# Gated linear attention between two expert layers: scores in 32-row tiles and a new order of work

### What does this kernel compute?

```python
x = x + 0.5 * ffn(layernorm(x))          # mixture of 8 experts, top 2, capacity 2048
x = x + attn(layernorm(x))               # the part that is rewritten
x = x + 0.5 * ffn(layernorm(x))          # the same experts again

def attn(x):                             # B = 8, L = 1024, D = 256, 16 heads of 16
    q, k, v = (heads(x @ W.T + b) for W, b in ((Wq, bq), (Wk, bk), (Wv, bv)))
    scores = einsum('bhqd,bhkd->bhqk', q, k) * causal * gamma ** position_of_query
    return unheads(einsum('bhqk,bhkd->bhqd', scores, v)) @ Wo.T + bo

def ffn(x):                              # tokens = x as (8192, 256)
    logits = tokens @ wg                 # top 2 of softmax(logits), normalised to sum 1
    h = gelu(einsum('ecd,edf->ecf', dispatched, w_gate))
    return gates * einsum('ecf,efd->ecd', h, w_down)[their slots]
```

### What was edited?

The attention is rewritten, and both its neighbours follow:

- Scores: a head pair needs 32 rows. The queries lie in `qx` with the even and the odd head of each pair apart; a product now has 32 rows, 128 keys and 256 columns (2 heads by 128 tokens), and four such products, one for each 32-row group, write to the four banks `ps_w[0..3]`. A chunk takes 24 of them. The queries are spread once a block, by 8 DMAs.
- Banks: all four hold scores at the start of a slot; then bank 0 takes values, bank 1 keys by token and the result, banks 2 and 3 the projections.
- State: `ps_st` accumulates over a batch row in PSUM; DVE only multiplies it by `head_mask`.
- Values go with their bias straight from PSUM into `vx` (DVE); keys by token are copied by ACT; DVE takes two of four score banks and ACT two, which POOL masks.
- The normalisation into `xn` goes from DVE to ACT. The rows behind the attention are stored as they are, with mean and rstd in the table's columns; the second expert layer subtracts and multiplies after its gather, on DVE, as the first does. The router takes centred weights `wgc`. The residual is loaded a second time (`xr`).
- Order: slot j holds scores of chunk j, outputs and result of chunk j-1, keys and values of chunk j+1. Loads and stores move from POOL's queue to SP's.

The core of the diff:

```diff
-            def scores(t, b, s):
-                pe.wait_ge(qd_in[t % 2], 16 * HH * (2 * b + t // 2 + 1))
-                pos = slice(t * CH, (t + 1) * CH)
-                for g in range(4):
-                    bank = take(f"s{t}{g}", b)
-                    k, hs = g // 2, slice(4 * (g % 2), 4 * (g % 2) + 4)
-                    last = three(nc, ps_w[bank][:], kh[s][:, k, pos], kl[s][:, k, pos],
-                                 qd[t % 2][:, 0, k, hs, :], qd[t % 2][:, 1, k, hs, :], True, True)
-                    last.then_inc(full[bank], 1)
+            def scores(r, j, first):
+                q, b, s, t = place(r, j)
+                pe.wait_ge(vx_ready, q + 1)
+                pe.wait_ge(kd_ready, q + 1)
+                if not first:
+                    pe.wait_ge(x2_ready, q)
...
                 pos = slice(t * CH, (t + 1) * CH)
                 for k in range(KD):
+                    for n, (keys_of, part) in enumerate(((kh, 0), (kl, 0), (kh, 1))):
+                        for g in range(NSUB):
+                            rows = slice(32 * g, 32 * g + 32)
+                            last = nc.tensor.matmul(ps_w[g][:, k * 2 * CH:(k + 1) * 2 * CH], keys_of[s][rows, k, pos],
+                                                    qx[s][rows, part, k, :, pos], start=(n == 0), stop=(n == 2),
+                                                    skip_group_check=True)
+                last.then_inc(s_done, 1)
...
+            def slot(r, j, first=False):                       # TensorE
+                q, b, s, t = place(r, j)
+                nxt = (j + 1) // TPB % 2
+                scores(r, j, first)
+                if not first:
...
+                    outputs(r, j - 1)
+                pe.wait_ge(ss_dve, 2 * q + 2)
...
+                keys_by_token(nxt, (j + 1) % TPB, (j + 1) % NV)
+                values(nxt, (j + 1) % TPB)
+                if t == 0:
+                    pe.wait_ge(xtl_ready, b + 2)
                     for k in range(KD):
+                        pe.wait_ge(ss_act, 2 * q + k + 1)
+                        queries(1 - s, k)
+                if t in (1, 2):
+                    pe.wait_ge(ss_act, 2 * q + t)
+                    keys(1 - s, t - 1)
+                if not first:
+                    result(q - 1, (j - 1) % 2)
+                    if j <= NR - 1:
+                        running_state(j - 1)
...
+            def outputs(r, i):
+                q, b, s, t = place(r, i)
+                pe.wait_ge(ss_dve, 2 * q + 2)
+                pe.wait_ge(masked, 2 * q + 2)
                 if i > 0:
+                    pe.wait_ge(st_ready, (NR - 1) * r + i)
...
+            def running_state(r, i):                           # DVE
+                dve.wait_ge(st_done, (NR - 1) * r + i + 1)
+                nc.vector.tensor_tensor(state[i % 2][:], ps_st[:], c["head_mask"][:].unsqueeze(1).to_broadcast([P, KD, P]),
+                                        ALU.mult).then_inc(st_ready, 1)
...
-                    if i == 0:
-                        nc.vector.tensor_tensor(state[0][:], ps_st[:], mask, ALU.mult).then_inc(st_added, 1)
-                    else:
-                        ch.link(nc.vector.tensor_tensor(fresh[:], ps_st[:], mask, ALU.mult))
-                        nc.vector.tensor_tensor(state[i % 2][:], fresh[:], state[(i - 1) % 2][:],
-                                                ALU.add).then_inc(st_added, 1)
...
+            def projected(ch, r, i):
+                q, b, s, t = place(r, i)
+                dve.wait_ge(y_done, q + 1)
...
+                nc.vector.tensor_tensor(x2[s][:, t, :], ps_w[1][:, 0:D], xr[s][:, t, :], ALU.add).then_inc(x2_ready, 1)
+                dve.wait_ge(x2_ready, q + 2)
+                ch.link(nc.vector.bn_stats(stats3[:], x2[s][:, t, :]))
+                step_past(dve, c["passed"])
+                last = nc.vector.bn_aggr(mv3b[:, t, :], stats3[:])
...
+            def slot(ch, r, j, first=False):                   # DVE
+                q, b, s, t = place(r, j)
+                if t == 1:
+                    roots_in(ch, b + 2)
+                if j >= 2 and not first:
+                    running_state(r, j - 2)
+                scores(q, j % 2)
+                if t == 0:
+                    turned(b + 1, 1 - s)
+                if not first:
+                    heads(q - 1, (j - 1) % 2)
+                values(q + 1, (j + 1) % NV)
+                if t == 0:
+                    queries(b + 1, 1 - s)
+                if t == 1:
+                    low_queries(b + 1, 1 - s)
+                if not first:
+                    projected(ch, r, j - 1)
+                if t == 2:
+                    statistics_in(1 - s, turns(r, j // TPB + 3))
+                if t == 3:
+                    variances_in(ch, 1 - s, turns(r, j // TPB + 3))
+                    logits_out(b - 1)
...
+            def expand_queries(b, s):                          # SP
+                sp.wait_ge(ql_ready, b + 1)
+                for h in range(HH):
+                    rows = slice(h * HD, (h + 1) * HD)
+                    sp.dma_start(qx[s][rows, :, :, h % 2, :].bitcast(F32), q2[rows].bitcast(F32)).then_inc(qx_in[s], 16)
...
-            if table is None:
-                norm(0, GATHERS)
+            norm(0, GATHERS)
```

More of the change, by code:

```diff
@@ L849, in ps, with several @@
             return ctx.enter_context(nc.psum_tensor(f"a_{name}", shape, F32))
-        def pair(name, shape, dt=F32):
-            return [sb(f"{name}{i}", shape, dt) for i in range(2)]
+        def several(n, name, shape, dt=F32):
+            return [sb(f"{name}{i}", shape, dt) for i in range(n)]
+        NR = S // CH
+        NSUB = 4
+        NV = 4
         w_hi, w_lo = c["w_hi"], c["w_lo"]
         bq_c, bk_c = sb("bq_c", [P, KD]), sb("bk_c", [P, KD])
-        bkv_r = sb("bkv_r", [P, 2 * D])
@@ new lines, in attention @@
+        kh, kl = several(2, "kh", [P, KD, BLK], F32R), several(2, "kl", [P, KD, BLK], F32R)
+        ss = several(2, "ss", [P, NSUB, KD, 2, CH])
+        kd = several(NV, "kd", [P, D])
+        vx = several(NV, "vx", [P, H // 2, 4, HD])
+        oth, otl = several(2, "oth", [P, KD, CH], F32R), several(2, "otl", [P, KD, CH], F32R)
+        state = several(2, "state", [P, KD, P])
+        stats2, mv2, sd2, rs2, nm2 = (sb(n, [P, TPB] + d) for n, d in (("st2", [6]), ("mv2", [2]), ("sd2", []),
+                                                                       ("rs2", []), ("nm2", [])))
@@ L874, in attention @@
+        stats3, mv3b, mv3, sd3 = sb("st3", [P, 6]), sb("mv3b", [P, TPB, 2]), sb("mv3", [P, NT, 2]), sb("sd3", [P, NT])
         ps_t = ps("ps_t", [P, KD, BLK])
-        ps_w = [ps(f"ps_w{i}", [P, BLK]) for i in range(NW)]
-        ps_o = ps("ps_o", [P, KD, CH])
+        ps_w = [ps(f"ps_w{i}", [P, BLK]) for i in range(NSUB)]
+        ps_o = ps("ps_o", [P, 4, CH])
         ps_st = ps("ps_st", [P, KD, P])
-        b_in, chain = sem("b_in"), sem("chain")
-        x_in, x2_out = [sem(f"x_in{i}") for i in range(2)], [sem(f"x2_out{i}") for i in range(2)]
@@ L881, in attention @@
[L881 to L887, removed]
@@ L896, in attention @@
-        tv = table[:, 0:D].rearrange("(b i p) d -> b p i d", i=TPB, p=P)
[L897 to L938, removed]
@@ new lines, in attention @@
+        b_in, zeroed, chain = sem("b_in"), sem("zeroed"), sem("chain")
+        x_in, xr_in, x2_out, qx_in = ([sem(f"{n}{i}") for i in range(2)] for n in ("x_in", "xr_in", "x2_out", "qx_in"))
+        ve2, sd2_ready, rs2_ready, xn_ready = sem("ve2"), sem("sd2_s"), sem("rs2_s"), sem("xn_s")
+        x_turned, xth_ready, xtl_ready = sem("x_turned"), sem("xth_s"), sem("xtl_s")
+        q_done, q_taken, qh_ready, ql_ready = sem("q_done"), sem("q_taken"), sem("qh_s"), sem("ql_s")
+        k_done, kt_ready, kh_ready, kl_ready = sem("k_done"), sem("kt_s"), sem("kh_s"), sem("kl_s")
@@ new lines, in _ @@
+            for b in range(2):
+                load_x(b, b)
+            with nc.allow_non_contiguous_dma(reason="two columns of biases"):
+                sp.dma_start(bq_c[:], bq.rearrange("(k p) -> p k", p=P)).then_inc(b_in, 16)
+                sp.dma_start(bk_c[:], bk.rearrange("(k p) -> p k", p=P)).then_inc(b_in, 16)
+            sp.dma_start(bv_r[:], bv.unsqueeze(0).to_broadcast([P, D])).then_inc(b_in, 16)
+            sp.dma_start(bo_r[:], bo.unsqueeze(0).to_broadcast([P, D])).then_inc(b_in, 16)
@@ new lines, in _ @@
+            for b in range(2):
+                load_residual(b, b)
+            for b in range(2):
+                sp.wait_ge(xn_ready, 2 * (b + 1))
+                load_x(b + 2, b)
+            sp.wait_ge(zeroed, 1)
+            expand_queries(0, 0)
+            sp.wait_ge(zeroed, 2)
+            with sp.Fori(0, B) as r:
+                for j in range(1, NR + 1):
+                    slot(r, j)
+            for s in range(2):
+                sp.wait_ge(x2_out[s], 32 * (B + 1))
+                sp.wait_ge(x_in[s], 16 * (B + 2))
@@ L1008, in _, with low_keys, masked_scores @@
```

(205 more changed lines are left out.)

467 lines of the change are left out of this document (152 added, 315 removed).

### What does the profiler show before the change?

How to read it: one execution, slowest core, us unless ns; L and a number is a source line. 1 busy time by engine, 2 the same in 40 slices (tenths; PEclk the granted TensorE clock), 3 DMA queues, 4 the chain that set the end, 5 groups by cost and what they waited for, 6 DMA issues and landing times. The chain is left out here.

```text
span 2380.3 us, 42393 instructions
## 1 busy us (share of the span) xinstructions
PE 2168.9 (91%) x15551; PEld 1885.5 (79%) x15553; DVE 1457.7 (61%) x3098; ACT 794.9 (33%) x1509; POOL 1174.1 (49%) x1149
## 2 busy tenths in 40 slices
PE   5389999999999984999999999739999999999997
PEld 4278989989999973777777777528999998999986
DVE  6756566565665654676776777684545545555554
ACT  4423233232332331333333333342323323323332
POOL 5266666666666663343333433315445444444444
PEclk8789999999999996999999999879999999999998
DMA  8723332433342332232232222332423333233333
GB/s 266 119 66 60 67 79 46 83 79 47 80 80 47 80 45 62 54 81 73 61 86 53 79 74 61 91 23 72 80 47 83 61 66 78 46 80 80 45 79 44
DMA packets 154660, 172.77 MB, mean 73 GB/s; under 512 B 41056, under 2 KB 134496, under 8 KB 154464
## 3 DMA queue, kind: packets, MB, share of 16 engines
q0 software_dynamic: 61760, 97.21, 22.2%
q1 hardware_dynamic: 91888, 64.60, 10.9%
q10 hardware_dynamic: 976, 10.50, 1.4%
HBM read 103.73 MB, written 62.20 MB: 70 GB/s over the span
## 5 line engine op out<-in xcount | busy, mean ns | idle before, releaser
L678 ACT ACTIVATE f_gelu<-f_ps_up 128x512 f32<-128x512 f32 x514 | 307.3, 598 | 974.9 <-PE f_ps_up L71 974.9
L723 DVE CAST f_gh<-f_gelu 128x512 fp32r<-128x512 f32 x514 | 239.0, 465 | 616.9 <-ACT f_gelu L678 613.6
L69 PE MATMUL f_ps_out<-f_wdh,f_gh 128*128 128x256 f32 x2048 | 575.3, 281 | 4.5 <-DVE f_gl L64 4.4
L70 PE MATMUL f_ps_out<-f_wdh,f_gl 128*128 128x256 f32 x2048 | 572.2, 279 | 0.0
L71 PE MATMUL f_ps_out<-f_wdl,f_gh 128*128 128x256 f32 x2048 | 570.8, 279 | 0.0
L69 PE MATMUL f_ps_up<-f_xh,f_wgh 128*128 128x512 f32 x1028 | 412.9, 402 | 6.0 <-DVE f_xl L64 6.0
L69 PEld LDWEIGHTS f_ps_out<-f_wdh,f_gh 128*128 128x128 f32 x2048 | 385.9, 188 | 34.1 <-DVE f_gl L64 12.1
L71 PE MATMUL f_ps_up<-f_xl,f_wgh 128*128 128x512 f32 x1028 | 408.4, 397 | 0.0
L70 PE MATMUL f_ps_up<-f_xh,f_wgl 128*128 128x512 f32 x1028 | 408.3, 397 | 0.0
L70 PEld LDWEIGHTS f_ps_out<-f_wdh,f_gl 128*128 128x128 f32 x2048 | 384.9, 188 | 22.9
L71 PEld LDWEIGHTS f_ps_out<-f_wdl,f_gh 128*128 128x128 f32 x2048 | 385.4, 188 | 0.0
(11 more groups left out here) (238 smaller groups left out, 3496.8 us busy)
## 6 DMA issues: line engine op xcount, KB each, us to landing
f_wg_raw<-in_w_gate SPq DMA_DIRECT2D x18, 1024.0 KB, 4.9
f_wd_raw<-in_w_down SPq DMA_DIRECT2D x18, 1024.0 KB, 8.7
a_qd<-a_q SPq DMA_DIRECT2D x512, 32.0 KB, 2.0
a_xb<-after_moe POOLq DMA_DIRECT2D x18, 512.0 KB, 4.6
out_rows<-a_x POOLq DMA_DIRECT2D x17, 512.0 KB, 5.1
dispatch_rows<-a_xn POOLq DMA_DIRECT2D x17, 512.0 KB, 3.9
r_x<-in_x SPq DMA_DIRECT2D x16, 512.0 KB, 9.4
f_xg<-in_x,f_idx_row POOLq DMA_INDIRECT x128
```

The lines of the kernel that those rows point to most:

```text
L69: nc.tensor.matmul(out, ah, bh, start=first, stop=False)
L70: nc.tensor.matmul(out, al, bh, start=False, stop=False)
L678: nc.scalar.activation(g[s][:], ps_up[s][:], ACT.Gelu).then_inc(g_ready, 1)
L723: nc.vector.tensor_copy(gh[s][:], g[s][:]).then_inc(gh_ready, 1)
```

### How fast was the old version?

| | |
|---|---|
| time, median of 3 | 2384.53 us (2381.62 to 2384.83) |
| the profiled execution's own time | 2381.83 us |
| its span in the trace | 2380.3 us |
| mean granted clock of TensorE | 0.961 |
| PE busy over the span | 2168.9 us (91%) |
| PEld (weight loads, beside PE) | 1885.5 us (79%) |
| DVE busy | 1457.7 us (61%) |
| POOL busy | 1174.1 us (49%) |
| ACT busy | 794.9 us (33%) |

### What did the forecast say?

TensorE was taken to bound the attention. Scores save 8 us a block, new waits return 3 to 4; blocks fall from 36.6 to 30 to 32 us, sixteen give back 75 to 105 us: 2294 us, range 2250 to 2345.

### What happened to the run time?

Change in run time: -3.3%.

The changed kernel takes 2304.41 us, median of 4 runs (2295.93 to 2309.22), against 2383.66 us before (2381.62 to 2384.83). The ratio of the runs is 0.9665, with an interval of 0.9632 to 0.9697: 79 us faster.

The account below looks back on a forecast made before the run.

Parts of the forecast that it names:

- TensorE sets the pace, and score work is what it loses: Attention: TensorE busy 113.75 of 119 us; a chunk's scores fall from 2.75 to 0.7 us, 8 us a block.
- New waits through DVE give back 3 to 4 us a block: Attention slots: scores wait for the previous result's addition, outputs for the masked state; 0.5 to 2 us a slot.
- The 0.4 us that it gives for a statistic: DVE's queue in the attention: each statistic standing before the masked state was put at 0.4 us.
- A block of 30 to 32 us, the sixteen give back 75 to 105 us: Whole attention: a block falls from 36.6 to 30 to 32 us, saving 75 to 105 us over sixteen blocks.
- A few us either way at the stage's ends: Start and end of the attention stage: worth a few us either way; DVE has room for the second expert layer's normalisation.
- DVE falls to about 21 us a block: DVE in the attention: loses state addition and first normalisations, falls to about 21 us a block, does not become the limit.
- the saved addition of the state: DVE in the attention: the state's addition is no longer needed, 0.83 us less each time.
- The strongest way to the other side: Attention scores: 32-row tiles run serially, 24 products take 2.8 us, new waits add 2 us a block, 2415 us; slower 0.09.

### Why was the prediction right?

Forecast were 2294 us and a range of 2250 to 2345; measured were 2304. The main cause of the 79 us: a chunk's score products take 0.91 us of TensorE instead of 2.75, because four groups of 32 rows work side by side, and the new order with the state summed in PSUM lets TensorE go on with other work instead of waiting for DVE. Both are needed. With the tiles put alone into the old kernel the time was 2374 us, as TensorE then waited 6.2 us a block instead of 1.5, most of it for the four banks of the scores. With the old products in the changed kernel it was 2376 us; with both it was 2304.

- *TensorE sets the pace, and score work is what it loses.* Right. The forecast took 0.7 us a chunk for six rounds of four products and 8 us off a block; measured were 0.91 us, and TensorE's busy time fell by 7.1 us a block. That it is the running side by side was shown by putting all 24 products on one row group: 3.06 us a chunk. The Trainium skill, page "TensorE: Matmul & The Clock Gate", section "Measured speedup vs the span model", gives 3.07 for four row tiles at 512 columns. The traces agree roughly, at 256 columns: the 24 products are 3.4 times faster on four row groups than on one (3.06 over 0.91), and 3.0 times faster than the old twelve (2.75 over 0.91).
- *New waits through DVE give back 3 to 4 us a block.* Right in kind and place, too large in size. The product with the state, the keys by token and the scores wait 2.8 us a block for DVE, where the old kernel waited 1.5, so 1.3 us were given back. With the statistics of each result moved behind the masked state in DVE's queue the wait for the state was gone and the kernel took 2283 us, 22 less, so this term was one of order, as the forecast said. The 0.4 us that it gives for a statistic stands in none of the rows that it names; in the changed kernel one takes 0.43 us.
- *A block of 30 to 32 us, the sixteen give back 75 to 105 us.* Measured were 31.1 us and 94 us, but the forecast's own terms do not give its range: 36.6 less 8 plus 3 to 4 is 31.6 to 32.6 us, or 64 to 80 us over sixteen blocks and a time of 2304 to 2320 us. The measured sum is 37.0 less 7.1 plus 1.3, or 31.2 us. That the figure came so close is in part luck: 0.9 us too much saved and about 2 us too much waiting lie on opposite sides, and the slip in the addition made up for the rest.
- *A few us either way at the stage's ends.* It was 7.7 us, all of it on the wrong side: 2.0 before, 3.0 behind the last product, 2.6 for the first normalisation of the second expert layer. Inside that layer the normalisations cost nothing that shows, as forecast.
- *DVE falls to about 21 us a block.* It fell to 20.0 us (257 us busy in 400). But the forecast counted the saved addition of the state only as 0.83 us off a sum that does not bind. It is worth the whole gain: with the addition put back alone the kernel took 2381 us, with 2.7 us a block more of waits and 2.6 us more of TensorE's own time, at a granted clock of 0.92 instead of 1.00. The 0.83 us was a mean of two cases. In the kernel before the addition takes 0.42 us, or 1.65 us where it starts 1.0 us after POOL's subtraction for the keys' low part (`a_kl`, 2.38 us). Put back into the changed kernel it takes 0.43 us, or 1.45 us where it starts after POOL has begun to mask scores, and the outputs wait for it. The Trainium skill, page "SBUF — State Buffer", section "Who interferes with whom", says that a DVE instruction with two SBUF inputs contends with a GpSimd (POOL) instruction that reads SBUF, and that the order of issue decides which of two blocks; the traces agree (0.43 against 1.45 us). The masking by `head_mask` that is left reads PSUM and one SBUF tensor, and it took 0.41 to 0.43 us throughout.
- *The strongest way to the other side: the tiles run one after another, and new waits come on top, 2415 us.* The tiles do not run one after another (0.91 us a chunk). The new waits would not have come on top: with the old products, 2.75 us a chunk, in the changed kernel TensorE waited 0.6 us a block, less than in the kernel before, and the time was 2376 us. The kernel with all tiles on one row group took 2497 us in one execution, as the clock fell too. The forecast had no term for the clock anywhere. In the traced execution of the changed kernel it was not needed, 1.00 from 1000 to 1400 us; with the addition of the state back it was 0.92, and with the tiles alone in the old kernel 0.96.

What the forecast did not see is the dependence: it added the parts as if each had its own price. The normalisations, which it named with the state's addition, were worth 6 us by the medians when they were moved back to DVE, which is not clear of the noise. What the PSUM sum of the state would be worth in the old order was not run.

### What carries over to other kernels?

When four small products can run side by side, price with them the emptying of the four banks they fill: in the old order the scores waited 39.2 us in 400 us for their banks and the tiles gained 9 us, in the new one 5.8 us, and they gained 71. In a chain through a second engine, look at what stands right before the awaited instruction in its queue, and at whether a third engine works on SBUF data at that moment (0.43 us became 1.45); the engine's total says little. To price a part of a change, add it to the old kernel as well as taking it out of the new one: here the tiles were worth 9 us one way and 71 us the other, and both are true. And add the terms of a forecast up once more; a range that its own terms do not give can come true by luck.

### What did the runs show of the hardware that was not expected?

- TensorE's granted clock fell while it was busy without a pause. With all score products on rows 0 to 31, PE was busy for 99% of the stretch from 1100 to 1200 us at a granted clock of 0.81. It was 1.00 up to 1102 us and 0.50 from 1104 to 1108 us, behind a chunk's serial products (1100.0 to 1103.1 us); behind the next chunk's (1111.2 to 1114.3 us) it stayed at 1.00 up to 1122 us. With the old products of 128 rows by 512 columns in the same places, 2.75 us a chunk, it was 1.00 at 98% busy. The two kernels differ in the rows, the columns and the number of the products, and the first ran only once; which of these goes with the clock is open.
- Short waits went with the clock as well, but not each time. With the state's addition put back, the outputs waited 2.3 us for the state 16 times from 1000 to 1400 us; in the 3 us behind 14 of these waits the granted clock was 0.50 to 0.81, behind the other two 1.00. Over the whole stretch it was 0.92. In the changed kernel, whose waits for the state were 0.8 us, it was 1.00, also behind its one wait of 2.2 us (for a bank, at 1015 us).
- The same DVE addition of 128 by 256 took 0.43 or 1.45 us. The 16 short ones began before POOL's masking or with none beside them, the 16 long ones 0.08 to 0.11 us after it.
